# A two-layer cross-attention kernel: the second normalisation's transposes move between the transposed scores, the closing periods take the common order, and the last low parts are split over two engines

**Trace summary.** How to read it: one execution, slowest core, us unless ns; L and a number is a source line. 1 busy time by engine, 2 the same in 40 slices (tenths; PEclk the granted TensorE clock), 3 DMA queues, 4 the chain that set the end, 5 groups by cost and what they waited for, 6 DMA issues and landing times.

```text
span 936.2 us, 21454 instructions
## 1 busy us (share of the span) xinstructions
PE 883.3 (94%) x7448; PEld 807.9 (86%) x7448; DVE 665.4 (71%) x1484; ACT 602.3 (64%) x1289; POOL 590.2 (63%) x969
## 2 busy tenths in 40 slices
PE   6879999999999999999999999999999999998885
PEld 3668998899999999999999899999999999997784
DVE  4655876777777777777777777778777777775656
ACT  3545677676667676766677676666676766675542
POOL 5223377766666767666667666666777666666755
PEclk9679999999999999999999999999999999999998
DMA  5623444443344444333444443344443433444001
GB/s 152 129 55 44 69 78 80 64 70 63 59 68 79 79 81 63 65 62 53 79 79 80 75 66 61 62 59 79 79 81 64 71 61 57 69 73 64 11 4 35
DMA packets 56674, 63.67 MB, mean 68 GB/s; under 512 B 8051, under 2 KB 44021, under 8 KB 56566
## 3 DMA queue, kind: packets, MB, share of 16 engines
q1 hardware_dynamic: 56134, 61.51, 37.1%
q10 hardware_dynamic: 432, 0.79, 0.7%
HBM read 15.87 MB, written 8.39 MB: 26 GB/s over the span
## 4 chain that ended last, share of the span: by engine, by line
PE 51%; DVE 17%; issue 9%; DMA 7%; SPq 6%; ACT 5%; POOL 5%; DVEq 0%; POOLq 0%; ACTq 0%
PE X L543 14%; DVE neg_max L990 8%; DMA k_stack<-k_hi 7%; PE X L459 6%; PE S L560 6%; PE X L339 6%; SPq L302 5%; PE X L576 3%; PE S L339 3%; PE S L475 3%; PE X L377 2%; POOL rstd L1265 2%; PE S L377 2%; ACT hn L728 2%; DVE x L1176 2%
## 5 line engine op out<-in xcount | busy, mean ns | idle before, releaser
L1307 POOL TENSOR_TENSOR a_lo<-act_f,a_hi 128x512 fp32r<-128x512 f32 x124 | 158.9, 1292 | 18.8 <-ACT a_hi L718 18.7
L881 ACT ACTIVATE probs_all<-S 120x512 f32<-120x512 f32 x256 | 135.1, 601 | 34.2 <-PE S L560 30.5
L459 PE MATMUL X<-hT_lo,w_hi 128*128 128x256 f32 x512 | 155.1, 303 | 0.5 <-ACT v_aug L815 0.4
L543 PE MATMUL X<-w_lo,a_hi 128*128 128x256 f32 x512 | 147.3, 288 | 0.0
L990 DVE TENSOR_REDUCE neg_max<-S 128x8 f32<-128x960 f32 x128 | 142.4, 1152 | 4.3 <-PE S L475 2.4
L459 PE MATMUL X<-hT_hi,w_hi 128*128 128x256 f32 x512 | 144.8, 283 | 0.0
L459 PE MATMUL X<-hT_hi,w_lo 128*128 128x256 f32 x512 | 144.3, 282 | 0.0
L543 PE MATMUL X<-w_hi,a_lo 128*128 128x256 f32 x512 | 144.0, 281 | 0.0
L543 PE MATMUL X<-w_hi,a_hi 128*128 128x256 f32 x512 | 143.7, 281 | 0.0
L724 ACT ACTIVATE late<-X 128x512 f32<-128x512 f32 x128 | 77.0, 602 | 85.9 <-PE X L459 85.9
L1262 POOL TENSOR_SCALAR var_eps<-mv 128x2 f32<-128x2 f32 x95 | 18.3, 193 | 179.8 <-DVE mv L973 177.3
(11 more groups left out here) (172 smaller groups left out, 2456.4 us busy)
## 6 DMA issues: line engine op xcount, KB each, us to landing
q_stack<-q_hi SPq DMA_DIRECT2D x62, 256.0 KB, 5.3
xs<-in_x_dram SPq DMA_DIRECT2D x32, 256.0 KB, 2.7
q_stack<-q_lo SPq DMA_DIRECT2D x31, 256.0 KB, 7.1
out_dram<-x_tiles SPq DMA_DIRECT2D x31, 256.0 KB, 2.1
k_stack<-k_hi SPq DMA_DIRECT2D x128, 60.0 KB, 4.6
cs<-in_ctx_dram SPq DMA_DIRECT2D x32, 120.0 KB, 2.2
k_stack<-k_lo SPq DMA_DIRECT2D x64, 60.0 KB, 4.4
act_f<-in_L_xattn_W_dram SPq DMA_DIRECT2D x1, 1024.0 KB, 7.0
```

The costliest lines, as they stand in the source:

```text
L459: last = nc.tensor.matmul(o, (w1_hi, w1_lo)[s][:, c, m * P:(m + 1) * P], (hT_hi, hT_lo)[v][:, c], start=(n == 0), stop=(n == len(parts) - 1))
L543: last = nc.tensor.matmul(X[:, 0, t * D:(t + 1) * D], (a_hi, a_lo)[s][:, u, lo:lo + P], (w2_hi, w2_lo)[v][:, 2 * u + i], start=(u == 0 and ...
L881: nc.scalar.activation(probs[:, 2 * p:2 * p + 2], S[0:LK, (p + 2) % 4].rearrange("k (h q) -> k h q", h=2), ACT.Exp).then_inc(probs_set, 1)
L1307: G.tensor_tensor(a_lo[:, u], act_f[:, u], a_hi[:, u].bitcast(F32), ALU.subtract).then_inc(a_split, 1)
```

**Timings so far.**

- median of three executions: 943.09 us
- the profiled execution's own time / its span: 938.07 us / 936.2 us
- TensorE matmul busy: 883.3 us (94%)
- VectorE / ScalarE / GpSimd busy: 665.4 us (71%) / 602.3 us (64%) / 590.2 us (63%)
- stretch 40 to 840 us: TensorE busy, granted clock: 778.64 us, 0.99
- stretch 853.2 to 883.7 us (30.5 us): TensorE busy: 25.11 us
- stretch 883.7 to 908.2 us (24.5 us): TensorE busy: 20.65 us
- stretch 908.2 to 924.5 us (16.3 us): TensorE busy: 14.33 us

**Reference program.**

```python
# x: (32, 256, 256)   ctx: (32, 120, 256)   H = 16 heads of DH = 16, FF = 1024
# layer 0: softmax cross-attention and a feed-forward block
qn = layer_norm(x, ln_q_g, ln_q_b)
q, k, v = heads(qn @ Wq + bq), heads(ctx @ Wk + bk), heads(ctx @ Wv + bv)
attn = softmax(q @ k.T / sqrt(DH))
x1 = x + (attn @ v) @ Wo + bo
h  = layer_norm(x1, ln_ff_g, ln_ff_b)
x2 = x1 + silu(h @ W1 + b1) @ W2 + b2
# layer 1: linear attention with elu features, then a normalisation
Q_phi, K_phi = elu(x2), elu(ctx)
Z   = 1 / (Q_phi @ K_phi.sum(1) + 1e-6)
x3  = x2 + (Q_phi @ (K_phi.T @ ctx)) * Z
out = layer_norm(x3, gamma, beta)
```

**Patch.** On TensorE `hidden_columns` moves behind `down(1)` and the first two pairs of `scores_T`; the next four pairs stand together behind `down(2)`. `down(3)` now always stands ahead of the last two pairs and `attend`, and the separate orders of the periods without a new batch are gone on all engines. On ScalarE the normalisation `hn` and the high part `hT_hi` move behind the third and fourth hidden units' high parts and the queries' high part; on VectorE `hT_lo` moves behind `kp_hi`; on GpSimd the second hidden unit's low part (`hidden_lo(1)`) moves ahead of `scale_and_shift(1, ...)`, from which `hn` takes its factors. For the last batch the low parts of hidden units 2 and 3 move from VectorE to GpSimd, with a semaphore of their own. No arithmetic changes.

```diff
 # TensorE, ffn_down and scores_T
-                if t == 0:
+                if t == 0 and is_last(d) and u >= 2:
+                    pe.wait_ge(a_late, u - 1)
+                elif t == 0:
                     pe.wait_ge(a_split, done(d, NU, u + 1))
...
                 if p == 2:
                     pe.wait_ge(maxT_split, done(a))
-                    if b is not None:
-                        pe.wait_ge(hT_split, done(b))
+                if p == 3 and b is not None:
+                    pe.wait_ge(hT_split, done(b))
 # TensorE, period
-                if f is None and b is not None:
-                    attention_rows(b)
-                    up(0)
                 if e is not None:
                     q_phi_columns(e, a)
-                if f is not None and b is not None:
+                if b is not None:
                     attention_rows(b)
...
-                if f is not None or b is None:
-                    up(0)
+                up(0)
...
+                down(1)
+                if a is not None:
+                    scores_T(a, b, 0)
+                    scores_T(a, b, 1)
                 if b is not None:
                     hidden_columns(b, a)
-                down(1)
-                if a is not None:
-                    for p in range(4):
+                down(2)
+                if a is not None:
+                    for p in range(2, 6):
                         scores_T(a, b, p)
-                down(2)
-                if a is not None:
-                    scores_T(a, b, 4)
-                    scores_T(a, b, 5)
-                if g is not None or a is None:
-                    down(3)
+                down(3)
                 if a is not None:
                     scores_T(a, b, 6)
                     scores_T(a, b, 7)
                     for G in range(H // 4):
                         attend(a, d, f, G)
-                    if g is None:
-                        down(3)
 # ScalarE, period
                     hidden_hi(1)
                     gate(3)
-                if b is not None:
-                    act.wait_ge(shift2, done(b))
-                    wait(act, hT_ps, number(b))
-                    normalise(1, hn, x1).then_inc(hn_set, 1)
-                if not is_last(d):
                     hidden_hi(2)
-                if b is not None:
-                    act.wait_ge(hT_ps, done(b))
-                    wait(act, f1_ps, NU * number(b))
-                    nc.scalar.copy(hT_hi[:], S[:, 1].rearrange("p (k q) -> p k q", k=KD)).then_inc(hT_hid, 1)
-                if not is_last(d):
                     hidden_hi(3)
                 if f is not None:
                     act.wait_ge(q_ps, done(f))
                     wait(act, q_stacked, 16 * Q_DMAS * number(f))
                     columns_hi(q_hi, 1).then_inc(q_hid, 1)
+                if b is not None:
+                    act.wait_ge(shift2, done(b))
+                    wait(act, hT_ps, number(b))
+                    normalise(1, hn, x1).then_inc(hn_set, 1)
+                    act.wait_ge(hT_ps, done(b))
+                    wait(act, f1_ps, NU * number(b))
+                    nc.scalar.copy(hT_hi[:], S[:, 1].rearrange("p (k q) -> p k q", k=KD)).then_inc(hT_hid, 1)
 # VectorE, period
-                    if is_last(d):
-                        last_hidden_lo(d, 2)
-                        last_hidden_lo(d, 3)
-                    elif f is not None:
+                    if f is not None:
                         key_low()
                     mixed_scale(e)
...
-                if b is not None:
-                    dve.wait_ge(hT_hid, done(b))
-                    lo_part(hT_lo[:], S[:, 1].rearrange("p (k q) -> p k q", k=KD), hT_hi[:]).then_inc(hT_split, 1)
...
                     V.tensor_copy(kp_hi[:], k_phi[:, d.slot]).then_inc(kp_hid, 1)
-                if e is not None:
-                    mean_variance(2, stat3, mv3, e)
+                if b is not None:
+                    dve.wait_ge(hT_hid, done(b))
+                    lo_part(hT_lo[:], S[:, 1].rearrange("p (k q) -> p k q", k=KD), hT_hi[:]).then_inc(hT_split, 1)
 # GpSimd, period
+                if is_last(d):
+                    pool.wait_ge(f2_ps, number(d))
+                    for u in (2, 3):
+                        pool.wait_ge(a_hid, done(d, NU, u + 1))
+                        G.tensor_tensor(a_lo[:, u], act_f[:, u], a_hi[:, u].bitcast(F32), ALU.subtract).then_inc(a_late, 1)
...
                 hidden_lo(0)
+                hidden_lo(1)
                 if b is not None:
                     scale_and_shift(1, mv2, var2, rstd2, mean2, shift2, hn_set, b, 1.0)
-                hidden_lo(1)
...
+                hidden_lo(2)
+                hidden_lo(3)
                 if a is not None:
...
                     last.then_inc(x_bo_set, 1)
-                hidden_lo(2)
-                hidden_lo(3)
```

More of the change, by code:

```diff
@@ L155, in build @@
             sem(n) for n in ("passed", "ones_set", "wq_ordered", "fixed_set", "ident_set"))
-        k_fixed = sem("k_fixed")
+        k_fixed, a_late = sem("k_fixed"), sem("a_late")
         bq_ps, b1_ps, rows_ps, w_hid, dense_hid, gain_set, proj_set = (
@@ L665, in period @@
                         ffn_tilt()
+                down(1)
+                if a is not None:
+                    scores_T(a, b, 0)
+                    scores_T(a, b, 1)
                 if b is not None:
                     hidden_columns(b, a)
-                down(1)
-                if a is not None:
-                    for p in range(4):
-                        scores_T(a, b, p)
                 down(2)
                 if a is not None:
-                    scores_T(a, b, 4)
-                    scores_T(a, b, 5)
-                if g is not None or a is None:
-                    down(3)
+                    for p in range(2, 6):
+                        scores_T(a, b, p)
+                down(3)
                 if a is not None:
@@ L742, in period @@
                     return
-                def copies():
+                if e is not None:
+                    act.wait_ge(x2_mined, done(e))
+                    nc.scalar.activation(q_phi[:], q_phi[:], ACT.Exp).then_inc(x2_exped, 1)
+                if b is not None:
                     wait(act, aug_ps, number(b))
@@ L746, in copies @@
                     copy_attention(1)
-                if f is None and b is not None:
-                    copies()
-                if e is not None:
[L751 to L756, removed]
                 if f is not None:
@@ L818, in period @@
                     last.then_inc(v_copied, 1)
-                if not is_last(d) and (f is not None or b is None):
+                if not is_last(d):
                     gate(0)
@@ L1129, in period @@
                     hidden(d, 1)
-                if f is None and b is not None:
-                    attention_out(b)
                 if e is not None:
@@ L1200, in period @@
                     row_stats(2, x3, stat3)
+                    mean_variance(2, stat3, mv3, e)
                 if f is not None:
```

**Forecast.** The prediction took TensorE to bound the steady periods, with hn nearly the only recurring wait. Savings of 13 + 2 + 5 + 1.2 = 21 us led from 943.1 to 922 us, 8 times in 10 between 914 and 931.

**Effect.** Change in run time: +8.8%.

The changed kernel takes 1026.2 us in the median (1023.94 to 1030.15, four executions), against 942.97 us for the kernel before in the same comparison: 1.088 times as long, with a 95% interval of 1.084 to 1.093. The forecast was 922 us.

The account below looks back on a forecast made before the run.

Parts of the forecast that it names:

- The stall before the transposes of hn goes: TensorE, steady periods: down projection work (1.42 us) and two score pairs go first, so hn ends almost exactly when TensorE arrives.
- GpSimd's new order costs up to 1.28 us on hn's factors: GpSimd: the low part now running first takes 1.28 us, so hn's factors come later by up to that.
- The strongest way to the other side, 949 us: hn as late as before, probabilities held up, 0.7 us stall in 29 periods: 949 us; slower overall had chance 0.03.
- 13 us for the steady stalls before hn: TensorE, steady periods: 13 of the 14.9 us of waits for hn, without the longest stop, are saved.
- 8.2 us for the closing periods: Closing periods: savings of 2 us on the longest stop, 5 us around the elu and 1.2 us on a subtraction.
- the elu of the periods without a new batch: Two periods without new batch: down(3) ahead of last scores and attend covers the 3.1 us elu, saving 2.5 us twice.
- The waits for hn, counted at 2 us: Closing periods: TensorE's longest stop for hn, 2.2 us, should shrink by about 2 us.
- The split of the last low parts, counted at 1.2 us: Last period: one of two subtractions, read as 1.21 us each, no longer queues on VectorE, saving 1.2 us.

**Why the prediction was wrong.**

The main cause of the measured outcome, 1026.2 us: on GpSimd the change moves `x_bo`, the sum of x and the output bias (1.41 us), behind two low parts (2.57 us), and `x_bo` is what releases the x buffer for the next load. In the kernel before the load landed less than 0.1 us before VectorE read it. After the change VectorE stood 123.7 us in 30 stops at the statistics of x, which its program has ahead of `x2` and its elu, and TensorE stood 76.1 us for these two (below: the waits for the elu). With a third buffer for x, and `x_bo` just as late, the changed kernel took 910.45 us; with this one block moved in the kernel before, that kernel took 1073.48 us (one execution). The cause is shown from both sides. That the single block loses more than the whole change fits this too: the other moves of the change are worth some 33 us once the load is out of the way (943.68 to 910.45 us).

Point by point:

- *The stall before the transposes of hn goes.* Right. The prediction put 1.42 us of down projection and two score pairs ahead of them and expected hn to come just in time; TensorE's wait for hn fell from 17.1 to 2.8 us.
- *GpSimd's new order costs up to 1.28 us on hn's factors.* This is the step that failed. Of GpSimd's reordering the prediction counted only the low part that moved ahead of the factors. The diff moved a second thing, `x_bo` behind the low parts of units 2 and 3; this the prediction put at nothing, without a reason, and it did not ask who waits for `x_bo`. The load of x does, through its buffer, and the code of the load says so. In its place the runs showed 76.1 us of waits for the elu and the slower matmuls behind them, against 2.8 us for hn.
- *The strongest way to the other side, 949 us: hn as late as before, and the probabilities held up.* It looked for trouble on hn and on the exponentials, where none came; the real path ran over the DMA queue and VectorE and was nowhere in the text.
- *13 us for the steady stalls before hn.* The mechanism was right, the size too small. With three buffers for x, the last batch's context transposes, whose start closes the steady part, began at 808.0 us, against 827.4 us before: 19.4 us. The prediction added up the idle times that the profile lists, 0.48 us in the period shown. But the profile draws a matmul 0.28 us long while the next one starts 0.12 us after it. From the last matmul's start at 494.77 us to the transposes' at 495.53 us are 0.76 us, of which 0.12 are the normal step: the stall cost 0.64 us. Of the 31 stops 28 lie before the close of the steady part, and 28 times 0.64 us are 17.9 us; where the other 1.5 us come from stays open.
- *8.2 us for the closing periods.* Right in sum: from that start to the end of the span took 108.8 us before (936.2 - 827.4) and 100.3 us with three buffers (908.3 - 808.0). By TensorE's waits in these two stretches the three terms fared differently. Around the elu of the periods without a new batch, for which the prediction counted 5 us, the waits for the elu and for the low parts behind it (`qpT_lo`, `mix_lo`) fell from 8.2 to 3.5 us (1.8 us of either in the last period). The waits for hn, counted at 2 us, fell from 3.5 to 2.0 us. The split of the last low parts, counted at 1.2 us, does not show as a gain: the last stop before the final transposes grew from 1.8 to 3.2 us. The prediction had also misread its row: 1.21 us is the time of both subtractions and not of each. On GpSimd the two took 2.54 us ahead of the sum `x3`, which the last normalisation's statistics wait for, and VectorE's stop at these statistics, again ahead of the elu, grew from 2.41 to 3.51 us. No run holds one of these terms alone.

Where the 116.6 us between the changed kernel and the one with three buffers lie, up to the start of the last batch's transposes (924.6 and 808.0 us): 76.1 us are the two waits for the elu. Most of the other 40 us fits the clock. In the period shown, behind the pauses, the eight transposes of the attention output took 1.71 us of the chain and the six matmuls of the projection 2.06 us, at a granted clock of 0.57 to 0.59; with `x_bo` put back ahead of the low parts, so without the pauses, they took 0.87 and 1.38 us. That is 1.5 us. The starts of TensorE's matmuls in the two traces bear this out: over the 26 periods from the sixth on, a period took 30.42 us in the mean against 26.20 us. The two pauses make 2.78 us of the difference, the matmuls from the transposes of the elu to the end of the projection 1.43 us, and the rest of the period 0.01 us. Over the 26 periods these are 72 us of pauses and 37 us of slower matmuls; the remaining 7 us lie in the first five periods, while the pipeline fills. That the clock is what slows these matmuls is argued from the traces; no run holds the clock alone.

Putting `x_bo` back ahead of the low parts, with two buffers, did not make the change pay: 945.61 us, because TensorE's new order asks for the low part of unit 2 right behind the transposes of hn, and `x_bo` ahead of it made TensorE wait 26.0 us in 31 stops. The late `x_bo` is of use to that order; what it lacked was a buffer.

The trace bears out two statements of the Trainium skill. Its page "TensorE: Matmul & The Clock Gate", section "Architectural detail: the array is 16× 32×32, not 1× 128×128", says that VectorE's queue is strictly first in, first out. Here the elu's inputs were ready at about 525.3 us, when the down projection's last matmul ended, while the statistics ahead of it held VectorE for 4.57 us, until 527.45 us. Its page "Perfetto Trace Analysis", section "Optimization Strategy", says that the same gap coming back on the engine that should be full can mean too few buffers for the next tile. Here it came back some 30 times, and a third buffer removed it.

**What to carry to other kernels.**

For every instruction that a change moves, ask who waits for its semaphore, the transfers that reuse its input among them: `x_bo` looks like a sum with time to spare, but it is also the release of a buffer. Ask also how much slack it has: here it was less than 0.1 us. TensorE's list of waits does not show that; the DMA queue's does, 107.6 us in 30 stops for `x_bo` already in the kernel before. A place that must be early for one consumer and late for another asks for another buffer rather than for another place. And measure a stall of TensorE from start to start less the normal step, not by the idle time behind the ends that the profile draws.

**What the runs showed of the hardware.**

Two short pauses with little work between them, 1.74 and 1.36 us around two transposes in the changed kernel, were followed by a lower granted clock, 0.57 to 0.59. The kernel before with its 0.48 us stalls, and the changed kernel with `x_bo` put back and stops of 0.86 us, stayed at 0.99 from 40 to 840 us. With `x_bo` alone moved in the kernel before, the stretch behind the pauses was granted 0.50, the 1.2 GHz level throughout (the third number from the end):

```profile
513.00:516.00 3.00, 2.86 (x13) 2.87 (x14) 1.19 (x4) 1.84 (x5) 2.35 (x7) 0.50 0.85 114
```

So a lost microsecond on TensorE cost about half as much again in this kernel: 72 us of pauses came with 37 us of slower matmuls.

The same 256 KB load of x took longer when another transfer was issued close behind it. In the median it landed after 2.7 us in the kernel before, with `q_hi` issued 1.8 us behind it, and after 2.7 us with three buffers, with `q_hi` 3.0 us behind it. In the changed kernel, in the one with `x_bo` put back and in the one with `x_bo` alone moved, `q_hi` went out 0.5 us behind it, and it landed after 3.3 us in each. That the two transfers share the DMA engines is a likely reason; no run holds it alone.
